# One row-shifted tile in a dynamic convolution, and two buffers for the normalised sample in linear attention

### What does this kernel compute?

```python
x = x + dynamic_conv(gn(x))      # 3x3; per sample alpha = softmax(w2 relu(w1 mean + b1) + b2), weights = sum_k alpha_k experts_k
x = x + row_and_column_sweeps(gn(x))    # 4 x 63 steps: new = row + relu(conv1d(prev, 9 taps) + b)
x = x + linear_attention(gn(x))  # 8 heads, q and k = elu + 1 with rotary turns, plus a 3x3 depthwise convolution
x = x + row_and_column_sweeps(gn(x))
```

### What was edited?

Dynamic convolution: the centred sample (x minus the group mean) is written once, in a tile of 33 rows where the odd rows lie one place lower; the second row tap reads the same tile one row on. The scale of the group norm is put into the weights, and an identity is added to the mixed weights, so that the product has the residual in it. The weights are mixed in PSUM and kept in two buffers; the expert blocks are laid out by the host. ScalarE makes the high part, the high weights, the evacuation and both halves of the slot move; VectorE makes the low part. Four PSUM banks hold the chunks. Input statistics are taken two samples ahead. Attention: G has two buffers, loaded directly by DMA and normalised in place in two halves; transposes of sample m+2 go between the key products of m+1; some key products use the bank of q; group, turning back, result and slot moves stand elsewhere in the order.

```diff
-    xz_hi = [sb(f"xz_hi{u}", [P, 2, CB, WP], F32R) for u in range(2)]
+    xz_hi = [sb(f"xz_hi{u}", [P, J + 1, WP], F32R) for u in range(2)]
+    w_hi = [sb(f"w_hi{u}", [P, WT], F32R) for u in range(2)]
...
+            def centre(t, k):
...
+                for z in range(2):
+                    for part in (lo, hi):
+                        nc.scalar.activation(slots_of(xz_hi[k % 2], part, z), rows_of(raw[k % PER], part, z), ACT.Identity,
+                                             bias=minus_mean[part, :]).then_inc(hi_ready, 1)
...
+                nc.scalar.activation(chunk(raw[u_raw], q), conv[q][:, :], ACT.Identity, bias=beff).then_inc(evac_done, 1)
...
+            def products(n, q, w, x, first=False, last=False):
+                for blk in range(2):
+                    for dw in range(TAPS):
...
+                            mm = nc.tensor.matmul(conv[q][:, :], part[:, at:at + P], x[:, q * CB + blk:q * CB + blk + CB, dw:dw + W],
...
-                nc.vector.tensor_copy(xz_hi[u][:, :, :, 1:W + 1], xn[u]).then_inc(hi_ready, 1)
-
-            def residual(g, u_raw, q):
...
+            def remainder(m, k, z):
+                dve.wait_ge(hi_ready, m * 4 + (2 * z + 2))
+                for part in (lo, hi):
+                    nc.vector.scalar_tensor_tensor(out=slots_of(xz_lo[k % 2], part, z), in0=rows_of(raw[k % PER], part, z),
+                                                   scalar=minus_mean[part, :], in1=slots_of(xz_hi[k % 2], part, z).bitcast(F32),
...
-    xa = sb("xa", [P, J, W])
-    G = sb("G", [P, J // 2, 2 * W + 2])
+    G = [sb(f"G{u}", [P, J // 2, 2 * W + 2]) for u in range(2)]
...
+    def product_bank(b, e):
+        return q_ps if b >= 2 and e == 1 else kvh_ps
...
+                cells = G[u][:, 8 * z:8 * z + 8, 1:2 * W + 1]
+                nc.scalar.activation(cells, cells, ACT.Identity, bias=affine[:, bass.ds(m, 1), 1:2].rearrange("p a b -> p (a b)"),
...
+                if more:
+                    kvh_chunk(m + 1, 2, 0)
+                    kvh_chunk(m + 1, 2, 1)
+                if ahead:
+                    turn(m + 2, 0)
+                if more:
+                    kvh_chunk(m + 1, 3, 0)
+                    rotate(m + 1, 2)
+                    kvh_chunk(m + 1, 3, 1)
+                if ahead:
+                    turn(m + 2, 1)
```

More of the change, by code:

```diff
@@ L377, in dyn_conv @@
     sem = semaphores(nc, ctx, "dc")
+    lo, hi = slice(0, HALF), slice(HALF, P)
     raw = [sb(f"raw{u}", [P, J, W]) for u in range(PER)]
-    xn = [S[:, 2 * J:2 * BLOCKS, :, :].rearrange("p q j b -> p (q j b)").rearrange("p (m i w) -> p m i w", m=2, i=CB), sb("xn1", [P, 2, CB, W])[:, :, :, :]]
-    xz_hi = [sb(f"xz_hi{u}", [P, 2, CB, WP], F32R) for u in range(2)]
[L383 to L387, removed]
+    xz_hi = [sb(f"xz_hi{u}", [P, J + 1, WP], F32R) for u in range(2)]
+    xz_lo = [sb(f"xz_lo{u}", [P, J + 1, WP], F32R) for u in range(2)]
+    halves = lambda t: t.rearrange("p (b f) -> p b f", b=2)
+    ex_rest = sb("ex", [P, KE - 1, WT])
+    ex = [halves(S[:, 2 * J:2 * BLOCKS, :, :].rearrange("p q j b -> p (q j b)")[:, 0:WT])] + [halves(ex_rest[:, i, :]) for i in range(KE - 1)]
+    eye = sb("eye", [P, P])
+    w_hi = [sb(f"w_hi{u}", [P, WT], F32R) for u in range(2)]
+    w_lo = [sb(f"w_lo{u}", [P, WT], F32R) for u in range(2)]
     avg = sb("avg", [P, P])
@@ L404, in dyn_conv @@
     affine = [small[:, 56 + 4 * u:60 + 4 * u].rearrange("p (b a) -> p b a", b=2) for u in range(2)]
[L406 to L411, removed]
+    minus_mean, weight = small[:, 71:72], small[:, 72:76]
+    with_input = [(lo, 0, P, lo), (hi, 1, P + HALF, hi)]
+    conv = [ctx.enter_context(nc.psum_tensor(f"dc_conv{u}", [P, 512], F32)) for u in range(CH)]
+    mixed = ctx.enter_context(nc.psum_tensor("dc_mixed", [P, 2, 512], F32))
+    w_mix = mixed[:, :, 0:TAPS * P]
+    group_ps, gate_ps = (ctx.enter_context(nc.psum_tensor(f"dc_{x}", [P, 512], F32)) for x in ("group", "gate"))
+    group_ps = group_ps[:, 0:4].rearrange("p (a b) -> p a b", a=2)
+    hid_ps, logit_ps = gate_ps[0:HID, 8:9], gate_ps[:, 0:KE]
+    consts_in, ex_in, set_up = sem("consts_in"), sem("ex_in"), sem("set_up")
     raw_in = [sem(f"raw_in{u}") for u in range(PER)]
     x1_stored, s_done = sem("x1_stored"), sem("s_done")
-    xn_ready, hi_ready, lo_ready = sem("xn_ready"), sem("hi_ready"), sem("lo_ready")
-    conv_done, evac_done, w_ready = sem("conv_done"), sem("evac_done"), sem("w_ready")
+    hi_ready, lo_ready, mean_ready = sem("hi_ready"), sem("lo_ready"), sem("mean_ready")
+    conv_done, evac_done, beff_ready = sem("conv_done"), sem("evac_done"), sem("beff_ready")
+    w_mixed, w_hi_ready, w_ready = sem("w_mixed"), sem("w_hi_ready"), sem("w_ready")
     me_ready, group_done, var_ready = sem("me_ready"), sem("group_done"), sem("var_ready")
@@ L446, in walk @@
             chain.leave(TURNS)
+            for name in marks or {}:
+                marks[name] += (TURNS - 1) * per_turn
         sample(TURNS, 2)
@@ L515, in _ @@
             act.dma_start(b2s, b2.rearrange("(a k) -> a k", a=1).to_broadcast([P, KE])).then_inc(consts_in, 16)
[L516 to L538, removed]
@@ new lines, in _ @@
+            act.dma_start(eye[:, :], identity).then_inc(consts_in, 16)
+            act.dma_start(ex[0], halves(experts[:, 0, :])).then_inc(ex_in, 16)
+            act.dma_start(ex_rest[:, :, :], experts[:, 1:KE, :]).then_inc(ex_in, 16)
+            def centre(t, k):
+                m = t * PER + k
+                act.wait_ge(mean_ready, m + 1)
+                if not isinstance(m, int) or m >= 2:
+                    act.wait_ge(conv_done, m * CH - CH)
+                for z in range(2):
+                    for part in (lo, hi):
+                        nc.scalar.activation(slots_of(xz_hi[k % 2], part, z), rows_of(raw[k % PER], part, z), ACT.Identity,
+                                             bias=minus_mean[part, :]).then_inc(hi_ready, 1)
@@ L557, in sample @@
                 first, last = isinstance(n, int) and n == 0, isinstance(n, int) and n == B - 1
-                normalise(t, k, 1)
-                normalise(t, k, 2)
-                normalise(t, k, 3)
+                if not first:
+                    evacuate(n * CH - 1, (k - 1) % PER, CH - 1, n - 1)
+                if not isinstance(n, int) or n >= 2:
+                    to_slot(n - 2, (k - 2) % PER, (k - 1) % 2, 1, n)
+                evacuate(n * CH, k % PER, 0, n)
+                if not last:
+                    centre(t, k + 1)
+                evacuate(n * CH + 1, k % PER, 1, n)
                 if not last:
                     hidden(n + 1)
+                evacuate(n * CH + 2, k % PER, 2, n)
+                if not last:
+                    exps(n + 1)
                 if not first:
-                    to_slot(n - 1, (k - 1) % PER, k % 2, n + 1)
+                    to_slot(n - 1, (k - 1) % PER, k % 2, 0, n + 1)
                 if not last:
-                    normalise(t, k + 1, 0)
-                    exps(n + 1)
+                    high_weights(n + 1, (k + 1) % 2)
             act.wait_ge(set_up, 7)
-            act.wait_ge(consts_in, 8 * 16)
+            act.wait_ge(consts_in, 9 * 16)
+            centre(0, 0)
             hidden(0)
-            normalise(0, 0, 0)
             exps(0)
+            high_weights(0, 0)
             walk(act, sample)
-            to_slot(B - 1, (B - 1) % PER, 0, B + 1)
+            evacuate(B * CH - 1, B % PER - 1, CH - 1, B - 1)
+            to_slot(B - 2, (B - 2) % PER, (B - 1) % 2, 1, B)
+            to_slot(B - 1, (B - 1) % PER, 0, 0, B + 1)
         @block.tensor
@@ L605, in products_low @@
[L605 to L612, removed]
+            def products(n, q, w, x, first=False, last=False):
+                for blk in range(2):
+                    for dw in range(TAPS):
+                        at = (blk * TAPS + dw) * P
+                        for j, part in enumerate(w):
+                            mm = nc.tensor.matmul(conv[q][:, :], part[:, at:at + P], x[:, q * CB + blk:q * CB + blk + CB, dw:dw + W],
+                                                  start=(first and blk == dw == j == 0), stop=(last and blk == 1 and dw == TAPS - 1))
+                return mm
@@ new lines, in products_high, with products_low @@
+            def products_high(n, q, u):
+                if q == 0:
+                    pe.wait_ge(w_ready, n + 1)
+                if q % 2 == 0:
+                    pe.wait_ge(hi_ready, n * 4 + (q + 2))
+                wait_from(pe, evac_done, n * CH + (q + 1 - CH))
+                products(n, q, (w_hi[u], w_lo[u]), xz_hi[u], first=True)
+            def products_low(n, q, u):
+                if q % 2 == 0:
+                    pe.wait_ge(lo_ready, n * 4 + (q + 2))
+                products(n, q, (w_hi[u],), xz_lo[u], last=True).then_inc(conv_done, 1)
@@ L636, in _ @@
+                products_low(n, 3, u)
+            pe.wait_ge(consts_in, 9 * 16)
             pe.wait_ge(set_up, 7)
@@ L730, in residual @@
```

(253 more changed lines are left out.)

161 lines of the change are left out of this document (73 added, 88 removed).

### Where does the old version spend its time?

The page is one execution under the profiler, slowest core; times in us unless marked ns, Lnnn a source line. Parts: engine busy times, 40 slices in busy tenths (PEclk is TensorE's granted clock), DMA queues, the critical chain, the costliest instruction groups (busy, mean ns, idle before and its releaser), DMA issues. The chain is left out here.

```text
span 3506.9 us, 71478 instructions
## 1 busy us (share of the span) xinstructions
PE 2863.0 (82%) x25684; PEld 2550.4 (73%) x25684; DVE 2284.3 (65%) x5085; ACT 1329.1 (38%) x2147; POOL 417.9 (12%) x695
## 2 busy tenths in 40 slices
PE   4666776999999999726778777777599999999891
PEld 3555556999999999712346656665599999999891
DVE  7888885666666666673105666666566666666864
ACT  3444442226642222233324545453222565222120
POOL 3434431000000000052100000001000000000402
PEclk9889888999999999957888988898799999999795
DMA  4322212000000000173024544553400000000569
GB/s 75 72 72 60 60 48 97 0 0 0 0 0 0 0 0 0 62 202 108 13 54 77 83 74 77 88 92 50 79 0 0 0 0 0 0 0 0 84 108 138
DMA packets 749238, 164.18 MB, mean 47 GB/s; under 512 B 743232, under 2 KB 743744, under 8 KB 744384
## 3 DMA queue, kind: packets, MB, share of 16 engines
q1 hardware_dynamic: 676224, 151.28, 21.6%
q10 hardware_dynamic: 72896, 11.27, 2.0%
HBM read 95.41 MB, written 67.11 MB: 46 GB/s over the span
## 5 line engine op out<-in xcount | busy, mean ns | idle before, releaser
L280 PE MATMUL L_conv<-L_x_hi,L_w_hi 128*128 128x256 f32 x5040 | 1253.3, 284 | 70.5 <-DVE L_w_lo L246 40.0
L280 PE MATMUL L_conv<-L_x_hi,L_w_lo 128*128 128x256 f32 x5040 | 1251.2, 283 | 0.0
L280 PEld LDWEIGHTS L_conv<-L_x_hi,L_w_hi 128*128 128x128 f32 x5040 | 961.2, 191 | 73.6 <-issue 40.1
L165 ACT ACTIVATE L_row_b<-S,L_bias 128x256 f32 (+1 forms) x1008 | 513.9, 510 | 1179.0 <-DVE L_x_hi L219 1155.7
L280 PEld LDWEIGHTS L_conv<-L_x_hi,L_w_lo 128*128 128x128 f32 x5040 | 960.3, 191 | 0.0
L229 DVE SCALAR_TENSOR_TENSOR S<-L_conv,L_neg_bias,L_row_b 128x256 f32 x1008 | 487.7, 484 | 511.8 <-PE L_conv L284 510.6
L284 PE MATMUL L_conv<-L_x_lo,L_w_hi 128*128 128x256 f32 x5040 | 772.0, 284 | 4.3 <-DVE L_x_lo L221 4.3
L284 PEld LDWEIGHTS L_conv<-L_x_lo,L_w_hi 128*128 128x128 f32 x5040 | 678.2, 191 | 6.2 <-DVE L_x_lo L221 6.2
L221 DVE TENSOR_TENSOR L_x_lo<-S,L_x_hi 128x256 fp32r<-128x256 f32 x1016 | 450.4, 443 | 34.7
L219 DVE TENSOR_SCALAR L_x_hi<-S 128x256 fp32r (+1 forms) x1016 | 320.6, 316 | 35.3
L602 PE MATMUL dc_conv<-dc_xz_hi,dc_w_hi 128*128 128x512 f32 x384 | 186.5, 486 | 96.7 <-DVE dc_w_lo L721 96.7
(11 more groups left out here) (179 smaller groups left out, 3284.8 us busy)
## 6 DMA issues: line engine op xcount, KB each, us to landing
dc_raw<-x SPq DMA_DIRECT2D x32, 512.0 KB, 6.6
x_scratch<-dc_raw SPq DMA_DIRECT2D x16, 1024.0 KB, 3.9
lp_xr<-x_scratch SPq DMA_DIRECT2D x16, 1024.0 KB, 6.1
x_scratch<-lp_xr SPq DMA_DIRECT2D x32, 512.0 KB, 6.0
at_xa<-x_scratch SPq DMA_DIRECT2D x32, 512.0 KB, 6.1
at_res<-x_scratch SPq DMA_DIRECT2D x32, 512.0 KB, 6.9
x_scratch<-at_res SPq DMA_DIRECT2D x64, 256.0 KB, 5.4
fs_buf<-x_scratch SPq DMA_DIRECT2D x32, 512.0 KB, 6.3
```

Of the source, the lines that this page charges most:

```text
L165: nc.scalar.activation(row_b[p][:, :, :], line(k, at_step(k, i), p), ACT.Identity, bias=bias[:, k:k + 1]).then_inc(row_b_ready[p], 1)
L280: nc.tensor.matmul(out, w[:, k, s * P:(s + 1) * P], x_hi[p][:, s:s + J, :], start=(s == 0 and n == 0), stop=False)
```

### How long did it take before?

| | |
|---|---|
| median of 3 runs | 3501.78 us (3494.16 to 3507.26) |
| profiled execution, its time and its span | 3508.67 us, 3506.9 us |
| busy TensorE, VectorE, ScalarE, GpSimd | 2863.0, 2284.3, 1329.1, 417.9 us |
| share of the span | 82%, 65%, 38%, 12% |
| granted TensorE clock | 0.903 of full speed |

### What happened to the run time?

Faster: a run takes 4.2% less time than it did.

The changed kernel takes 3353.45 us (median of 4 runs, 3347.6 to 3359.74) against 3503.38 us (median of 4); the ratio is 0.9576 (95% interval 0.955 to 0.9602), about 150 us faster. The predicted 3275 us was 78 us too low; the range 3190 to 3370 held it.

The account below looks back on a forecast made before the run. VectorE's work plus waits was taken to bound the dynamic convolution, overlapping waits attention, where no engine is full. 3502 - 112 (convolution) - 120 (attention) + 5 (clearing two tiles ahead of the first load) = 3275 us, range 3190 to 3370.

Parts of the forecast that it names:

- Dynamic convolution: forecast 112 us: Dynamic convolution: a sample falls from 31.1 to 24 us, 16 x 7 = 112 us less.
- VectorE's sum of work: Dynamic convolution: VectorE's work per sample falls from about 26.3 to 20.8 us; TensorE needs up to 21.7 us.
- 3 us of waits: Dynamic convolution: some 3 us of waits per sample are kept beside VectorE's work, so a sample takes 24 us.
- GpSimd's silence: Dynamic convolution: without GpSimd's large subtractions, three weight accumulations fall from 1.612 to about 1.1 us, 1.5 us off.
- counted as 4.1 us saved: Dynamic convolution: two slot moves of 2.055 us per sample go from VectorE to ScalarE, 4.1 us off VectorE.
- Attention: forecast 120 us: Attention: two buffers, a second product bank and the new order save 7.5 us a sample, 120 us.
- the waits for the product bank, q and the turned result: Attention, per sample: TensorE waits 3.6 and 3.2 us, VectorE 4.7 us; most of this 11.5 us should go, though overlapping.
- The slower end: ScalarE delays freeing raw tiles and weights: convolution sample 34 us, attention gains nothing, about 3550 us; slower 0.03.

### Why was the prediction right in its direction and 78 us off?

**What the time came from.** The kernel became faster by 150 us in two stages: in the profiled executions the dynamic convolution is 86 us shorter, attention 73 us. The main cause of the larger part is that GpSimd no longer does the large low-part subtractions. While one ran, VectorE's instructions were held: a squaring of 128 x 2 took 1.98 us and 0.16 us without, a weight accumulation 1.61 and 1.02, a slot move (a part of the finished sample written into S) 2.06 and 1.23. The old kernel with that subtraction cut to 4 of 64 columns, and no work moved, was already 70 us faster, with the products of the dynamic convolution spread over 429 us, where they took 493 before and 411 with the whole change: 64 of 82 us. TensorE's waits for the operands of the small statistics and gate products, which VectorE makes just behind the held instructions, fell there from 4.1 to 0.9 us a sample.

**Dynamic convolution: forecast 112 us, found 86.** The prediction listed work that leaves VectorE (residual additions, casts, slot moves) and took VectorE's sum of work plus 3 us of waits for the length of a sample. The sum was near: 20.8 us forecast, 19.4 us measured (75.25% of 25.8 us). That is partly luck, since the squaring and the affine step, which lost 2.7 us of hold, were not in it. The failing step is the 3 us of waits: VectorE stands still for 6.4 us a sample, since its work and TensorE's form a loop. Three extra instructions (2.06 us a sample) cost nothing ahead of VectorE's waits, and 25 us in the mixing of the weights, with TensorE's wait for the low weights growing from 5.6 to 7.7 us. What counts is the way from weights to weights, so a sample took 25.8 us and not 24.

**It credited the wrong part.** GpSimd's silence was in the sum with 1.5 us a sample, for the accumulations alone; the held squares, affine step and slot moves were on the same trace, and all four together made 6.2 us a sample, of which the stage gave back 4.0 when the subtraction alone was cut. The slot moves, counted as 4.1 us saved, were long because they were held: with one half put back on VectorE each took 1.20 us and the stage grew by 13.5 us only.

**Attention: forecast 120 us, found 73.** That the waits for the product bank, q and the turned result would go was right: the last fell from 4.7 to 0.2 us a sample. The failing step is that nothing new would wait. G is now the target of the load itself, so a load can start only when the sample two back is done with it, and in SyncE's queue it stood behind a load that waits for the slot move: ScalarE then waited up to 4.3 us, and TensorE behind it 4.7 us a sample for the variance. With that one order turned the kernel took 3292 us, TensorE's wait fell to 1.5 us a sample, and attention's loop from 537 to 482 us. With the order turned the gain, 73 + 55 = 128 us, would have met the forecast of 120, and the whole kernel was within 17 us of the predicted time.

**The slower end did not come.** ScalarE, with both slot moves, the centring and the evacuation, is busy for 66 of 100 us. VectorE waits for it 3.4 us a sample (1.5 for the centred tile, 1.1 for an evacuated chunk, 0.7 in the gate), which is about half of VectorE's idle time, but the sample takes 25.8 us and not 34; TensorE waits for nothing that ScalarE makes directly.

**What stays open.** The share of the two buffers in attention's gain: put alone into the old kernel they gave about 30 us by the medians (ratio 0.9914, 0.9887 to 0.9941), but the one execution that was profiled shows no shorter loop. No run separates the second product bank from the new order, nor the parts of the change that gave the convolution its last 18 us (429 to 411).

### What carries over to other kernels?

Before counting what a change takes off an engine, look for instructions that take far longer than the same form elsewhere: a 128 x 2 squaring of 1.98 us, against 0.16 for its like, was a hold here, and to take the holder away may be worth more than moving work. In a loop of engines ask in which stretch an instruction lies: the same three instructions were free in one and cost 25 us in the other. Where a staging tile is dropped and a DMA writes the working buffer, read the DMA queue too: a load that could start may stand behind one that can't.

### What did the runs show of the hardware?

VectorE and GpSimd held each other whole, not by sharing. A 128 x 2 squaring on VectorE that fell into a subtraction of 2.17 us on GpSimd ended 0.03 us behind it; a subtraction that began 0.17 us behind a slot move on VectorE took 3.02 us. The Trainium skill, SBUF — State Buffer, section "Who interferes with whom", says that a VectorE instruction with two SBUF inputs contends with a GpSimd instruction that reads SBUF, and calls this an exclusive lock in which the order of issue decides who is blocked. The trace agrees: the squaring, with both inputs in SBUF, took 1.98 us inside a subtraction and 0.16 us with it cut. The slot move, which has one tensor input, was held too (2.06 against 1.23 us). The same section of the Trainium skill names its operation (`tensor_scalar`) among those that can hold the shared ports in a two-port mode. No run here shows in which mode it ran.

The issue of a group of DMAs took longer right behind another group. Between 1850 and 2150 us, G's four DMAs took 6.4 to 7.4 us behind the result load and 3.7 to 5.5 us ahead of it; the result load's two took 3.2 to 3.4 us ahead and 5.4 to 7.3 us behind.
